# Two transformer layers on eight cores: first weights on another queue, more matmuls on zeros, other orders of work

**Profiler page.** One profiled execution on the slowest core, in us unless ns is written; L12 is line 12 of the kernel. 1 busy time (PEld: TensorE's weight loads), 2 busy tenths in 40 slices (PEclk: granted clock), 3 DMA queues, 4 the chain that ended last, 5 costly groups with the idle time before them and its releaser, 6 DMA issues.

```text
span 351.5 us, 4738 instructions; the slowest of 8 cores (343.3 to 351.5 us)
## 1 busy us (share of the span) xinstructions
PE 326.0 (93%) x1390; PEld 229.2 (65%) x1390; DVE 237.8 (68%) x648; ACT 145.3 (41%) x349; POOL 166.5 (47%) x177
## 2 busy tenths in 40 slices
PE   6989769569999999999999999999999999999990
PEld 6637524146666756688888765668888876676650
DVE  1469998946888745867554668685756546798444
ACT  3420311261253322657776452254766644243210
POOL 0001696761136653549535773364645535039721
PEclk9569989856999999999999999999999999999997
DMA  7921123331421210212000000543100000036600
GB/s 155 365 81 33 30 60 91 101 93 31 132 109 69 84 61 30 62 30 60 3 0 2 31 17 7 176 156 106 44 0 3 1 2 0 0 114 201 204 0 30
DMA packets 13133, 24.36 MB, mean 69 GB/s; under 512 B 2020, under 2 KB 3428, under 8 KB 12852
## 3 DMA queue, kind: packets, MB, share of 16 engines
q1 hardware_dynamic: 13108, 24.07, 21.9%
HBM read 23.37 MB, written 0.69 MB: 68 GB/s over the span
## 4 chain that ended last, share of the span: by engine, by line
PE 78%; DVE 13%; issue 4%; DMA 2%; ACT 1%; DVEq 1%; POOL 0%; SPq 0%; ACTq 0%; POOLq 0%
PE bank L676 16%; PE bank L289 12%; PE bank L291 12%; PE bank L290 12%; PE bank L629 4%; PE bank L593 4%; PE bank L617 3%; PE bank L592 2%; PE bank L631 2%; DMA wl_raw<-in_w_l 2%; PE bank L534 1%; DVE scratch L1065 1%; DVE scratch L1139 1%; DVE scratch L1101 1%; PE bank L414 1%
## 5 line engine op out<-in xcount | busy, mean ns | idle before, releaser
L1328 POOL TENSOR_TENSOR hid<-hid,row_w 128x512 f32<-128x512 f32 x63 | 80.9, 1291 | 54.2 <-DVE hid L1253 53.9
L873 ACT ACTIVATE hid<-bank 128x512 f32<-128x512 f32 x74 | 44.3, 599 | 86.5 <-PE bank L291 82.5
L289 PE MATMUL bank<-x_hi,ffn_hi 128*128 128x512 f32 x148 | 78.5, 530 | 0.5 <-DVE hid L1255 0.3
L1247 DVE SCALAR_TENSOR_TENSOR hid<-hid,bank 128x512 f32<-128x512 f32 x74 | 50.6, 684 | 35.3 <-ACT hid L873 35.2
L676 PE MATMUL bank<-hid,ffn_dn 128*128 128x512 f32 x148 | 73.4, 594 | 0.0
L291 PE MATMUL bank<-x_hi,ffn_lo 128*128 128x512 f32 x148 | 58.3, 394 | 0.0
L290 PE MATMUL bank<-x_lo,ffn_hi 128*128 128x512 f32 x148 | 58.0, 392 | 0.0
L1335 POOL TENSOR_TENSOR ffn_lo<-raw,ffn_hi 128x512 fp32r<-128x512 f32 (+1 forms) x19 | 27.8, 1464 | 54.8 <-ACT ffn_hi L884 54.8
L1253 DVE TENSOR_TENSOR hid<-bank,hid 128x512 f32<-128x512 f32 x64 | 44.2, 690 | 11.4 <-PE bank L291 9.8
L1316 POOL TENSOR_TENSOR scratch<-scratch 128x128 f32<-128x128 f32 x64 | 30.9, 506 | 25.6 <-DVE scratch L1229 25.6
L289 PEld LDWEIGHTS bank<-x_hi,ffn_hi 128*128 128x128 f32 x148 | 27.9, 188 | 17.7 <-issue 8.8
(11 more groups left out here) (194 smaller groups left out, 542.0 us busy)
## 6 DMA issues: line engine op xcount, KB each, us to landing
row_w<-cw_dram SPq DMA_DIRECT2D x64, 128.0 KB, 3.0
raw<-in_w_ffn SPq DMA_DIRECT2D x18, 256.0 KB, 2.6
row_w<-cw_dram SPq DMA_DIRECT2D x16, 256.0 KB, 3.5
ffn_dn<-in_w_dn SPq DMA_DIRECT2D x1, 1280.0 KB, 10.5
raw<-in_w_l SPq DMA_DIRECT2D x3, 384.0 KB, 3.3
ffn_dn<-in_w_dn SPq DMA_DIRECT2D x1, 1088.0 KB, 12.9
late_sb<-in_late SPq DMA_DIRECT2D x1, 952.0 KB, 7.3
resid<-in_xT SPq DMA_DIRECT2D x2, 256.0 KB, 6.2
```

The lines of the kernel that those rows point to most:

```text
L289: nc.tensor.matmul(out_, w_hi, m_hi, start=start, stop=False)
L873: nc.scalar.activation(hid[:, n % HELD, :], f_bank(n, 0)[:], ACT.Tanh, scale=0.5).then_inc(th_ready, 1)
L1247: nc.vector.scalar_tensor_tensor(out=h, in0=h, scalar=1.0, in1=f_bank(n, 0)[:], op0=ALU.add, op1=ALU.mult).then_inc(s_ready, 1)
L1328: nc.gpsimd.tensor_tensor(h, h, row_w[:, row, :], ALU.mult).then_inc(w_ready, 1)
```

**Starting point.**

| what | value |
| --- | --- |
| median of 3 runs | 352.94 us (352.66 to 353.36) |
| profiled execution: its own time, span of its slowest core | 353.29 us, 351.5 us |
| spans of the 8 cores | 345.3, 343.3, 349.1, 344.0, 351.5, 344.1, 345.3, 351.5 us |
| mean granted TensorE clock of the 8 cores | 0.965, 0.964, 0.950, 0.969, 0.946, 0.965, 0.964, 0.945 |
| busy on core 4: TensorE, VectorE, GpSimd, ScalarE | 326.0, 237.8, 166.5, 145.3 us |
| granted clock of TensorE between 9 and 24 us on core 0 | 1.00 |
| first loads, from issue to landing: x (256 KB), layer 0's q, k, v weights (192 KB), early constants (232 KB) | 6.2, 5.7, 5.9 us |

**Computes.**

```python
# layer 0, attention: 16 heads of 8; sq, sk = elu(q) + 1, elu(k) + 1
out_m = einsum('bhsd,mhde->mbhse', sq, memories) / clip(einsum('bhsd,mhd->mbhs', sq, memory_norms))
mem_out = sum over m of softmax_m(rel.mean(-1)) * out_m
kv_cum, k_cum = cumsum(sk x v over s), cumsum(sk over s)
local = einsum('bhsd,bhsde->bhse', sq, kv_cum) / clip(einsum('bhsd,bhsd->bhs', sq, k_cum))
x = layernorm(x + (sigmoid(gate) * mem_out + (1 - sigmoid(gate)) * local) @ w_o.T)
# layer 0, experts: 8 experts of 256, top 2, and 2 shared ones; ffn(x) = (silu(x w1) * (x w3)) w2
x = layernorm(x + shared(x) + sum of combine[e] * ffn_e(x))
# layer 1, attention: 8 heads of 128, one k and v for all, causal softmax, sinusoidal positions
x = layernorm(x + attention(x) @ Wo)
# layer 1, experts: 32 experts of 64, 4 of 8 groups, top 8, and one shared
x = layernorm(x + shared(x) + sum of combine[e] * ffn_e(x))
```

**Patch.** ScalarE's queue issues the load of the q, k, v weights, as its first instruction, while SyncE's queue issues x of group 0, the early constants and the two small gate loads. SyncE then waits for x and for those weights, and issues the remaining loads after that, with x of group 1 first. TensorE runs 20 matmuls on zeros in place of 13 ahead of its first step, and has a thread `w` of up to 60 more; its string takes two of them, at its start. All six strings of order are new; the other strings differ in the same manner as those shown.

```diff
-WARM = 13
+WARM, FILLERS = 20, 60
 SP_ORDER = (
-    "WWWWWWWWWWWWWWWSRRRRRRRRSRRRRRRRRWWWWWWWSRRRRRRRRRRRRRRRRSRRRRRRRRRRRRRRRRNN"
+    "WWWWWWWWWWWWSWRRRRRWRRRWSRRRRRRRRWWWWWWWSRRRRRRRRRRRRRRRRSRRRRRRRRNRRRRRRRRN"
 PE_ORDER = (
-    "AAAAaaBBBABAAAaAxABAABbxBBBbxyxxBxxxbxxxxxyyyxyyxyyyyFyFFxFyFFyFFEEFFFEFyFFyFEFEFFEEyFFFEFFFFEFFFFEF"
+    "wwAAAAAaAAaAAAaxAABABBBxbxxxxxxxxxBBxbxBBBxyBxFFFFyyFFxFFbEFFEFFEFFEFFFEFEyyFyEFyFyyyyyFFyFFFyFFEEFFFFy"
...
-    "FEFEFEFEFEFEFFEFEFEFEFEFEEEN"
+    "FFFFFFEEEFEEFFFFFFFEEEEEEEEEEN"
 DVE_ORDER = (
-    "AAgAAAAqAmaABAAAaBABBmBmamamamaaaBmBmmBBBbaBxbxxbxbBxbxbBxbxbbyyyyxxyxFyFFFyFyFFFFFFFyFyFFyFFFFFFFFF"
+    "AAgAAAAqAAmBaAmAmAAamamamaaamamBmaBBxxBxxBBxbxbxBxBBBBxBFxFFxFFbFFbFbFbFFbFFbFFbFFyyFyFyFyyFFyFFyFFF"
...
             sp.dma_start(resid[:, cols(0)], xT[:, cols(0)]).then_inc(x_loaded[0], 16)
-            sp.dma_start(wl0_raw[:], w_l0).then_inc(wl0_loaded, 16)
             sp.dma_start(early_sb[:], early).then_inc(early_loaded, 16)
             sp.dma_start(gate_row[:], gate.partition_broadcast(SEQS)).then_inc(gates_loaded, 16)
             sp.dma_start(gate_col[REL:DEN, :], gate.rearrange("(h a) -> h a", a=1)).then_inc(gates_loaded, 16)
+            sp.wait_ge(x_loaded[0], 16)
+            sp.wait_ge(wl0_loaded, 16)
+            sp.dma_start(resid[:, cols(1)], xT[:, cols(1)]).then_inc(x_loaded[1], 16)
             sp.dma_start(late_sb[:], late).then_inc(late_loaded, 16)
             sp.dma_start(bias0_sb[:], bias0.partition_broadcast(P)).then_inc(late_loaded, 16)
-            sp.dma_start(resid[:, cols(1)], xT[:, cols(1)]).then_inc(x_loaded[1], 16)
+            sp.dma_start(ffn_dn[0][:], w_dn0).then_inc(dn_loaded[0], 16)
             sp.dma_start(l1_sb[:], second).then_inc(l1_loaded, 16)
-            sp.dma_start(ffn_dn[0][:], w_dn0).then_inc(dn_loaded[0], 16)
...
+            def fillers():
+                for _ in range(FILLERS):
+                    nc.tensor.matmul(bank[7][:, 0:P], z_sb[:, 0, :], z_sb[:, 0, :], start=True, stop=True)
+                    yield
+
             pe.wait_ge(set_up, 1)
             for _ in range(WARM):
                 nc.tensor.matmul(bank[7][:, 0:P], z_sb[:, 0, :], z_sb[:, 0, :], start=True, stop=True)
...
-                F=up(), E=down(), N=last_norms()))
+                F=up(), E=down(), N=last_norms(), w=fillers()))
...
+            act.dma_start(wl0_raw[:], w_l0).then_inc(wl0_loaded, 16)
             act.wait_ge(set_up, 3)
             nc.scalar.activation(warm[:], half[:], ACT.Exp)
```

More of the change, by code:

```diff
@@ L107 @@
 SP_ORDER = (
-    "WWWWWWWWWWWWWWWSRRRRRRRRSRRRRRRRRWWWWWWWSRRRRRRRRRRRRRRRRSRRRRRRRRRRRRRRRRNN"
+    "WWWWWWWWWWWWSWRRRRRWRRRWSRRRRRRRRWWWWWWWSRRRRRRRRRRRRRRRRSRRRRRRRRNRRRRRRRRN"
 )
 PE_ORDER = (
-    "AAAAaaBBBABAAAaAxABAABbxBBBbxyxxBxxxbxxxxxyyyxyyxyyyyFyFFxFyFFyFFEEFFFEFyFFyFEFEFFEEyFFFEFFFFEFFFFEF"
-    "FFFEFEFEFEFFEFEEFEEFEFFFCFFEFFFEFCFFFEECCCFFCCCCFFCCFCFCcCFCcCuCCucCCcuCCcCCcuCCucCCucCCucCucCCucCuc"
-    "CuFcCucuFcuFuFFcEuFEuFFEFEFFEuFEuFEFEFEFEEEuFFFEFEEFEFFFFDFFEEFFFFDEFFFEDDDFFDDDDFFDDFDDFDDdFDDvdDDv"
@@ L114 @@
-    "dDDvdDDvdDDvdDDvdDFvdDDvdDFvdDDvdDFvdDEvdDFvdFEvdFFvdEvFFvEFFEFFEEvEEvFFFFFFEEEEvFFFNFFFFEFFFFFFEFFE"
-    "FEFEFEFEFEFEFFEFEFEFEFEFEEEN"
+    "wwAAAAaAAaAAAaxAABABBBxbxxxxxxxxxBBxbxBBBxyBxFFFFyFFxFFbEFFEFFEFFEFFFEFEyyFyEyFyyyyyFFyFFFyFFEEFFFFy"
+    "EFyFFEFEEEyFFFFEEEEFEFFEFFFCFFEEFFFFECEFFFCCCFFCCCCFFCCECFCCcFCCcuCCuCcCFcuCcCCcCuCCucCCucCCucCucCCu"
+    "cCucCuFcCucuFFcuFcuFuFFuFEEEFEFFuFFFuEFFEEEFEEEuFFEEEFFFEFFFFDFFEEFFFFDEFFFEDDDFFDDDDEFDDEDDFdDDvDDd"
+    "DDdDvDdDvdDvDDdvDdvDDdvDDdDvFdDDdvvDdvDdvDvdFFdvFvFdFFvFFvFFEEEFEFvFEvEFFFFEFFEEEvFEFFENFFFFFEFFFFFF"
@@ L116 @@
+    "FFFFFFEEEFEEFFFFFFFEEEEEEEEEEN"
 )
 ACT_ORDER = (
-    "AAVgVAAAaBaCBBWaWaWWWWbWxWWWWbbWxxWyxFFxFFFyFyFFyFyFFFFFFFFFFFFFWFFCFWCFWFCFCCCCWFcFcCuWcucCcuucCucc"
-    "uCcucucucucucucFuucuFWuFFWFuFuWuFFWuFFFFFFDFFDFDFDDDDFdFDddvFDdvdvDdvdvDdvdvdvdvFdvdvdvdvFdvvFvFFFvv"
-    "vFFFvFFFFNFFFFFFFFFF"
+    "AAVgVAAABaaCaBaBWWWWxWbWWWWWxxFFxFWxFWFWFFbFbFFyFFFFyFFyFyFyFFFFWFFWCFFCWFCFWCCCCFcFcCucWucCcuFucCuc"
+    "ucCcucucucucucucucuFWuFuWFFuFWuFuFWFuFFFFFFDFFDFDFDDDDFdDdvdDvddvdDvdvDvdvdvddvdFvdvvdvddvFvFvFFFvFv"
@@ L121 @@
+    "vFFFvFFFFFNFFFFFFFFF"
 )
 DVE_ORDER = (
-    "AAgAAAAqAmaABAAAaBABBmBmamamamaaaBmBmmBBBbaBxbxxbxbBxbxbBxbxbbyyyyxxyxFyFFFyFyFFFFFFFyFyFFyFFFFFFFFF"
-    "FFFFFFFFFFFFFFFFFCFFCFFFFFFFCFFFCCCFFFCFCuFCFuCFCuCuCCCuuCCCuuCCCuCCuuCCCuuCCuuFCFuFFuFFuFFFFFFuuFuF"
-    "FFFFFFFDFFFDFFFFFFFDFFFDDDFFFDDFvDFFDDvvDFvDDvDvDDvDvDDvDFvDDvDFvDDvDFvDvDFvFFFvFvFFFFFvvvFFFNFFFFNF"
-    "FFFFFFFFFFFFFFFFFFFFFFFFFFFNNN"
+    "AAgAAAAqAAmBaAmAmAAamamamaaamamBmaBBxxBxxBBxbxbxBxBBBBxBFxFFxFFbFFbFbFbFFbFFbFFbFFyyFyFyFyyFFyFFyFFF"
@@ L127 @@
+    "FFFFyFyFyFFFFFFFFFCFFCFFFFFFFCFFCFCCFFFCFCuCFCuFCCuuCCuCFuCCCuCuCCuCCuuCCCuuCCuFuCuFFFFuuFFFFFFuFFuF"
+    "uFFFFFFFFDFFFDFFFFFFFDFFFDDDFFDDFvDFvDDvDDDvDvvDDvDDvDDvDDvDvvFDDvDDvDvFvFFFFvFFvFFFFFFvvvFFFFFNFFFF"
+    "NFFFFFFFFFFFFFFFFFFFFFFFFFFNNN"
 )
 POOL_ORDER = (
-    "WWBWBWBBBWBWWWBWWBAWWWBFFFFFFFFFFFFFFFFWCWFWFFWFCFCWFCCCCCCCCCCCCCFCWFFCFWFFWWFFFFFDFFFFFFFDFDDDDDDD"
-    "DFDDDDFDDDFFDFFFNFFFFFFFFFFFFFFFN"
+    "WWWWBWWBWBWABBBBWBWWWWFFFFFFFFBFFFFFFFFWCWFWFFWFFCCFWCCCCCCCCCCCCFCCWFFWCFFWFFWFFFFFDFFFFFFDFDDDDDDD"
@@ L131 @@
+    "DDDDDDDFDFFFDFFFFNFFFFFFFFFFFFFFN"
 )
```

**Effect.** Change in run time: -4.1%.

| | before | after |
| --- | --- | --- |
| median | 353.15 us | 338.58 us |
| ratio, 95% interval | | 0.959 (0.9508 to 0.9673) |
| profiled execution, span of its slowest core | 353.29, 351.5 us | 340.16, 338.3 us |
| fastest core of that execution | 343.3 us | 333.9 us |
| TensorE busy on the slowest core | 326.0 us (93%) | 318.2 us (94%) |

The kernel is 14.6 us faster; 344 us was forecast, with a range that began at 339.5. One of the four runs of before, at 393.5 us, was in a slower state of the chip; it counts in the median and not in the ratio. (In the listing ahead, the new string of TensorE is misprinted in one place each for an A and a y; it begins `wwAAAAaAAaAAAax` and goes on `yBxFFFFyFFxFF`.)

What follows compares the result with a forecast made beforehand. TensorE is busy almost without a gap from 85 us, so only the earlier part moves the end; span 351.5 - 6 + 0.5 - 3.5 = 342.5, runs about 1.5 above it: 344 us, range 339.5 to 349.

Steps and rivals of the forecast that it cites:

- The bound: TensorE is busy 249.38 of 250 us from 85 us on, so only the first 85 us can move the end.
- the order's term: Between 55 and 85 us, expert work put ahead of group 1's last heads, about 14 us on TensorE, gains 3 to 4.
- The first matmul near 8.7 us: At the start, 22 matmuls on zeros end near 8.7 us; the first real matmul follows without an idle stretch.
- the clock kept on all cores: After the zeros at the start, all cores were expected to keep the granted clock.
- What the kept clock is worth: At the start, the slowest core's span falls 6 us to about 345; cores that started sooner lose up to 0.5.
- Loads one or two us sooner: At the start, x and the weights share the engines only with early constants and should land one or two us sooner.
- The forecast of another outcome: Hidden tiles delay group 1's chain on VectorE, some core's clock falls, late constants arrive later: 355 us; chance of slower 0.08.

**Why the prediction was right in direction and too small.**

The kernel went from 353.15 to 338.58 us. The main cause is the new order: expert tiles of group 0 now run on TensorE while group 1's attention heads, layer norm and routing pass through the other engines. They can, since group 0's attention goes first and ends sooner: on one core the first up-projection starts at 61.1 us and not at 76.9. The new orders alone, with the old start, took 343.10 us against 352.99. On a core that had the full clock at the start in both kernels, 9.0 of 9.4 us come from the stretch between 55 and 85 us. With that added expert work issued behind group 1's heads, and all else as changed, the gain was gone: 356.11 us with the tail of the heads left empty, and 1.0049 times before with as much expert work in it as before had. Both runs have group 0's attention as early as the changed kernel. So that is needed, since the tiles read its output, but it is not the gain by itself. Both also end slower than before, the second in part by a wait of 7.5 us for group 1's factors that the added work hides, so they show where the gain comes from and not its exact size.

- **The bound.** TensorE was said to be full from 85 us on, so that only the first 85 us can move the end. Right: after the change it is full from 85 us too, and the end is unchanged.
- **The step that failed: the size of the order's term.** The prediction found 13.9 us lost between 55 and 85 us and counted on 3 to 4 of them, because VectorE, busy 23.44 of 30 us, has two passes to make for each tile. The orders alone gave 9.9 us. VectorE did take the work: on core 1 it rose from 21.60 to 27.24 us in that stretch. TensorE's waits for it there, 2.9, 2.1 and 1.4 us for short steps of attention and of a layer norm, were gone all the same: most of group 0's chain was over by then, and expert tiles stood beside group 1's. On the slowest core VectorE still held it up for 1.8 and 1.4 us, so the limit that was feared exists and is small. The prediction named the clock's 6.3 us of the loss and then cut the whole to a quarter. The clock rose from 0.72 to 0.92 on core 1, and gave back 4.2 of the 9.0 us. Its count of the added work was low as well: the strings hold seven more down-projections ahead of the last step of group 1's heads, not five.
- **The first matmul near 8.7 us, and the clock kept on all cores.** Right in the changed kernel: 8.59 us on the slowest core, and 1.00 between 9 and 24 us on all eight. (6.74 + 9 x 0.21 is 8.6; the zeros ended at 8.35.) It is not safe, though: two other kernels with 22 zeros had one core each at 0.66 and 0.77.
- **What the kept clock is worth.** 6 us less 0.5 were counted, from the distance between the slowest core and those that kept the clock. Too much: the whole new start on the old orders gave 2.3 us (350.71 against 352.99), and 4.5 us on the new ones (343.10 to 338.58, with intervals that just overlap). With 22 zeros and the old loads, on the old orders, the two cores with the latest data kept the clock and did come down to 345.6 and 346.9 us. The new loads took most of that back: with them ScalarE waits 4.0 us on a late core for constants that are issued later and VectorE 2.2 us in turn, and the late cores end at 347.5 to 349.2. The cores with early data lose up to 2 us to the longer run of zeros. That the new loads cost this much is read from single profiles; the medians do not show it.
- **Loads one or two us sooner.** Wrong: the weights came 0.2 us sooner on the slowest core. With the old loads put back alone the kernel took 340.73 us, which differs from 338.58 by less than the intervals allow to tell.
- **The forecast of another outcome.** The path to a slower kernel, group 1's chain delayed on VectorE, did not come about as a loss: that chain does end some 10 us later (its expert weights reach TensorE at 109.45 us on core 1, against 99.79), but TensorE is busy all 30 us from 85 to 115, so nothing waits for it.

The errors had opposite signs: 9.9 where 3.5 stood for the orders, and 4.5 where 5.5 stood for the start. Their sum is the 5.4 us by which the forecast missed. Taken the other way round, the start first, the start gave 2.3 us, 3.2 less than its term, and the orders 12.1, 8.6 more than theirs. Either way the orders' term carries the miss, and that the start's error makes up for a part of it is luck.

**What to carry to other kernels.**

Where two independent groups of work pass through the same stages, look for the stretch in which one of them is a chain of short steps, bring the other one's chain to its end before that, and put its matrix work beside it. Count both the idle time of TensorE and what the low clock takes there, as both come back. A busy second engine (here VectorE, 72% of that stretch before and 91% after on one core) is a limit only for the time that it lacks: hold the work that is added to it (5.6 us here) against its free time (8.4 us) before the gain is cut down for it. And a gain on the slowest core is worth no more than the distance to the next cores after the change has acted on them too.

**What the runs showed of the hardware.**

- After the zeros, the clock between 9 and 24 us went along with the idle time before the first real matmul. Over the 64 core profiles of the eight kernels it stayed at 1.00 wherever that was 1.24 us or less, and on one core after 1.44 us. It fell after 1.31, 1.35, 1.45, 1.95, 2.08, 2.21 and 2.74 us, to a mean of 0.54 to 0.77. Since 1.44 us kept it and 1.31 lost it, the idle time alone does not decide; what else does is not shown.
- The zeros pass at two paces. On the slowest core after, TensorE has 6 or 7 passes in each microsecond from 2 to 5 us and 12 in each from 6 to 8. So 26 passes took 5.68 us on the slowest core before and 40 took 6.84 on the slowest after. The 22 zeros took from 6.7 to 8.1 us on the cores of one execution.
- The pace of 512-column matmuls shows the two levels in the chain of waits of the changed kernel, core 7 (start us, us, what):

```profile
61.84 0.43 PE bank L291
...
67.25 0.23 PE bank L291
...
69.83 0.25 PE bank L291
```

The granted clock was 0.50 between 62 and 66 us, and 1.00 between 67 and 68.2 and between 69.5 and 70.5.

The Trainium skill, page "TensorE: Matmul & The Clock Gate", section "Back-to-back issue gap", gives N / 1.2 ns cold and N / 2.4 + 2.5 ns warm for an isolated matmul. An estimate from that for 512 columns is 427 and 216 ns. The trace agrees at the lower clock (0.43 us), and its 0.23 to 0.25 us at the full clock lie somewhat above. For a stream of weight loads and matmuls the same section of the Trainium skill has about 131 ns at 512 columns; these matmuls stand in such a stream, and the trace has 0.23 to 0.25 us.
